# Layer 0 of an eight-core metaformer: projection, norm, routing and dispatch in one chunked stage, with results returned by accumulating scatters

**Trace summary.** The page is one execution under the profiler, slowest core; times in us unless marked ns, Lnnn a source line. Parts: engine busy times, 40 slices in busy tenths (PEclk is TensorE's granted clock), DMA queues, the critical chain, the costliest instruction groups (busy, mean ns, idle before and its releaser), DMA issues. The chain is left out here.

```text
span 1508.6 us, 48196 instructions; the slowest of 8 cores (1491.7 to 1508.6 us)
## 1 busy us (share of the span) xinstructions
PE 1245.5 (83%) x21159; PEld 957.1 (63%) x21159; DVE 883.0 (59%) x1587; ACT 809.5 (54%) x1333; POOL 773.4 (51%) x544
## 2 busy tenths in 40 slices
PE   5868999999999999996803999999538569698788
PEld 4533577867776776763503888888325368586566
DVE  3437877778787877813712454454136736455468
ACT  3312778788688888871412566666005626354134
POOL 3043479879787997973272000000634479950154
PEclk9976999999999999997755999999768879899779
DMA  3369122322322223101546677874213652621030
GB/s 116 96 160 258 40 67 91 106 68 71 93 82 91 70 90 106 65 36 38 190 159 227 217 277 262 285 280 159 85 52 92 191 125 64 136 61 31 1 98 31
DMA packets 96658, 179.83 MB, mean 119 GB/s; under 512 B 12880, under 2 KB 79584, under 8 KB 90816
## 3 DMA queue, kind: packets, MB, share of 16 engines
q1 hardware_dynamic: 89248, 112.78, 25.3%
q0 software_dynamic: 7200, 63.97, 12.2%
HBM read 130.60 MB, written 46.01 MB: 117 GB/s over the span
## 5 line engine op out<-in xcount | busy, mean ns | idle before, releaser
L957 DVE TENSOR_REDUCE part_max<-m_ps 128x1 f32<-128x512 f32 (+1 forms) x720 | 417.8, 632 | 121.4 <-PE m_ps L784 119.2
L930 ACT ACTIVATE prob<-s_ps 128x1024 f32<-128x1024 f32 x324 | 330.7, 1026 | 103.8 <-PE s_ps L803 102.6
L1040 POOL TENSOR_TENSOR prob<-prob 128x1024 f32<-128x1024 f32 x108 | 256.5, 2380 | 123.9 <-ACT prob L930 99.8
L784 PE MATMUL m_ps<-ks,qs 96*32 96x512 f16 (+1 forms) x2880 | 274.5, 375 | 14.9 <-DMA ks<-qk_scratch 12.1
L803 PE MATMUL s_ps<-qs,ks 128*32 128x256 f16 x5184 | 226.4, 276 | 17.7 <-ACT prob L930 9.0
L815 PE MATMUL acc_ps<-prob,vs 128*32 128x256 f32 x2592 | 223.5, 383 | 0.5 <-ACT taken_sb L868 0.3
L803 PEld LDWEIGHTS s_ps<-qs,ks 128*32 128x32 f16 x5184 | 170.1, 97 | 67.4 <-ACT prob L930 13.8
L784 PEld LDWEIGHTS m_ps<-ks,qs 96*32 96x32 f16 x2880 | 106.0, 98 | 55.5 <-DVE part_max L957 25.5
L1818 ACT ACTIVATE h<-h_ps,tile_bias 128x256 f32<-128x256 f32 (+1 forms) x208 | 88.0, 423 | 90.1 <-PE h_ps L155 60.9
L815 PEld LDWEIGHTS acc_ps<-prob,vs 128*32 128x32 f32 x2592 | 101.6, 111 | 47.3 <-ACT taken_sb L868 6.4
L1736 POOL DMA_INDIRECT w<-w_scratch,w_row x24 | 22.5, 939 | 210.6 <-PE y_ps L1797 203.7
(11 more groups left out here) (290 smaller groups left out, 2587.8 us busy)
## 6 DMA issues: line engine op xcount, KB each, us to landing
raw<-in_L_ffn_W SPq DMA_DIRECT2D x24, 1024.0 KB, 9.2
w_scratch<-parts SPq DMA_DIRECT2D x16, 1024.0 KB, 5.1
ks<-in_penalties SPq DMA_DIRECT2D x12, 504.0 KB
ks<-qk_scratch SPq DMA_DIRECT2D x9, 576.0 KB, 9.5
v_scratch<-v_tok SPq DMA_DIRECT2D x12, 384.0 KB, 2.5
rows<-x_sorted SPq DMA_DIRECT2D x17, 256.0 KB
y_sorted<-y SPq DMA_DIRECT2D x17, 256.0 KB, 4.7
w_in<-in_L_ffn_w SPq DMA_DIRECT2D x16, 256.0 KB, 3.0
```

The source lines that it names most:

```text
L784: mm = pe.matmul(m_ps[quarter * HD:(quarter + 1) * HD, n % BANKS, 0:size], qs[unit % Q_RING][0:3 * HD, h, first:first + HD], ks[unit // Q_ ...
L930: act.activation(prob[:, i % PROBS], s_ps[i % 2][:], ACT.Exp, scale=SCALE).then_inc(weighed, 1)
L957: dve.tensor_reduce(part_max[:, b, h * Q_TILES + tile, run:run + 1], m_ps[:, n % BANKS, 0:KEY_RUNS[run][1]], AX.X, ALU.max).then_inc(item_ ...
L1040: pool.tensor_tensor(prob2[:, pair % 2], prob[:, i % PROBS], prob[:, (i + 1) % PROBS], ALU.add).then_inc(paired, 1)
```

**Starting point.**

| what | value |
|---|---|
| device time, median of 3 (lowest to highest) | 1516.09 us (1512.14 to 1521.86) |
| span of the profiled execution, slowest core | 1508.6 us (cores 1491.7 to 1508.6) |
| PE busy (TensorE matmuls) | 1245.5 us, 83% |
| DVE busy (VectorE) | 883.0 us, 59% |
| ACT busy (ScalarE) | 809.5 us, 54% |
| POOL busy (GpSimd) | 773.4 us, 51% |
| DMA | 179.83 MB, mean 119 GB/s |

**Task.**

```python
x = x + L0_conv(_ln_c(x))          # ends in: out = einsum('oc,bchw->bohw', w_proj, out) + b_proj
t = _to_tokens(x)
t = t + L0_ffn(_ln_t(t))           # _ln_t: (v - mean) / sqrt(var + 1e-5)
x = _from_tokens(t, x)

def L0_ffn(x, Wr, br, ln_g, ln_b, W1, b1, W2, b2):
    logits = xt @ Wr + br
    probs = softmax(logits)
    top_p, top_idx = top_k(probs, 2)
    weights = top_p / top_p.sum(axis=-1, keepdims=True)
    xn = (xt - mu) * rsqrt(var + 1e-5)
    xe = xn[None] * ln_g[:, None] + ln_b[:, None]
    h = gelu(einsum('end,edh->enh', xe, W1) + b1[:, None], approximate=False)
    y = einsum('enh,ehd->end', h, W2) + b2[:, None]
    sel = take_along_axis(y_tok, top_idx[:, :, None], axis=1)
    return (weights[:, :, None] * sel).sum(axis=1)
# layer 1 (window attention, dense mixture of experts) is not touched
```

**Modification.** Projection, norm, routing and dispatch become one stage (`norm_route`) that goes through the tokens in 6 chunks of 384. Each chunk is projected, turned into rows by TensorE, normed per row, and routed by float32 products with the centred router weights. Chunks are taken in three batches of two: after each batch its tokens are ranked and its 12 scatters issued. A row's place is now its expert's region of 2,304 rows plus its rank there, which needs no knowledge of later tokens; a row also holds the token's expert weights and its number. The experts gather the rows of a tile by an indirect DMA (rows beyond an expert's count are read from spare rows), apply gain and shift on ScalarE with numbers that now travel in the weight block (b2, b1, gain and shift, 2.2 MB a block in all), weigh the result with the token's weight, and add it to a table in token order by an indirect DMA that accumulates. The table is cleared during the attention. The add-back (`add_rows`) reads that table in order, turns it and adds it. The gain is no longer multiplied into W1, and the second load of W1 and the bias made from it are gone.

```diff
+BATCHES = ((0, 1), (2, 3), (4, 5))
+COMB_AT = C
...
+def norm_route(core, x_cm, out_cm, w_proj, b_proj, wr, br, consts, norm_const, ident16, iota, eps5, eps_squared, x_region, tables, shared, w_dram, sems):
...
+            def outputs(c):
+                for m in range(CT):
+                    if c:
+                        pe.wait_ge(added, CT * (c - 1) + m + 1)
                     for k in range(CT):
+                        mm = pe.matmul(y_ps[:, m, 0:CH], w_proj[:, k, m * P:(m + 1) * P], out_cm[:, k, c * CH:(c + 1) * CH],
+                                       start=k == 0, stop=k == CT - 1)
+                    mm.then_inc(y_made, 1)
+
+            def turn(c):
+                b = batch_of[c]
+                pe.wait_ge(added, CT * (c + 1))
+                if c >= 2:
+                    pe.wait_ge(n_ready, c - 1)
+                for i in range(SUB):
+                    tok = slice(c * CH + i * P, c * CH + (i + 1) * P)
+                    for k in range(CT):
+                        mm = pe.matmul(normed(c, i)[:, k * P:(k + 1) * P], x_cm[:, k, tok], ident[:], start=True, stop=True)
                 mm.then_inc(turned, 1)
+                if c == 0:
+                    pe.wait_ge(wr_ready, 1)
+                if b >= 2:
+                    pe.wait_ge(slots_ready, b - 1)
+                for i in range(SUB):
+                    col = ((c - min(BATCHES[b])) * SUB + i) * E
+                    tok = slice(c * CH + i * P, c * CH + (i + 1) * P)
+                    for k in range(CT):
+                        mm = pe.matmul(lg_ps[:, b % 2, col:col + E], x_cm[:, k, tok], wr_c[:, k], start=k == 0, stop=k == CT - 1)
+                mm.then_inc(logged, 1)
+
...
+            outputs(0)
+            for c in range(NCH):
+                if c + 1 < NCH:
+                    outputs(c + 1)
+                turn(c)
+                for b in range(len(BATCHES) - 1):
+                    if last_of[b] == c - 1:
+                        ranks(b)
+            ranks(len(BATCHES) - 1)
...
         @block.scalar
         def _(act):
...
+            def roots(c):
+                tiles = slice(c * SUB, (c + 1) * SUB)
+                act.wait_ge(stats_ready, SUB * (c + 1))
+                act.activation(std[:, tiles, 0], mean_var[:, tiles, 1], ACT.Sqrt, scale=1.0 + EPS, bias=eps_squared[:, 0:1]).then_inc(rooted, 1)
+                act.activation(std[:, tiles, 1], mean_var[:, tiles, 1], ACT.Sqrt, bias=eps5[:, 0:1]).then_inc(rooted, 1)
+
+            def normalise(c):
+                act.wait_ge(norm_ready, c + 1)
+                if c >= 2:
+                    act.wait_ge(low_ready, c - 1)
+                for i in range(SUB):
+                    t = c * SUB + i
+                    act.activation(n32[:, c % 2, i], normed(c, i), ACT.Identity, scale=rstd[:, t, 0:1], bias=shift_back[:, t:t + 1])
+                    done = act.activation(halves16[:, t, 0:C], normed(c, i), ACT.Identity, scale=rstd[:, t, 0:1], bias=shift_back[:, t:t + 1])
+                done.then_inc(n_ready, 1)
+
+            act.activation(sqrt_set[:], eps5[:, 0:1], ACT.Sqrt).then_inc(sqrt_loaded, 1)
+            for c in range(NCH):
+                roots(c)
+                normalise(c)
+                for b in range(len(BATCHES)):
+                    if last_of[b] == c:
+                        act.wait_ge(odds_set, b + 1)
...
         @block.vector
         def _(dve):
...
+            def add(c):
+                for m in range(CT):
+                    dve.wait_ge(y_made, CT * c + m + 1)
+                    x = x_cm[:, m, c * CH:(c + 1) * CH]
+                    dve.scalar_tensor_tensor(out=x, in0=y_ps[:, m, 0:CH], scalar=b_proj[:, m:m + 1], in1=x,
+                                             op0=ALU.add, op1=ALU.add).then_inc(added, 1)
+
+            def stats(c):
+                dve.wait_ge(turned, c + 1)
+                if c:
+                    dve.wait_ge(stats_ready, SUB * c)
+                for i in range(SUB):
+                    dve.bn_stats(stat[:, i], normed(c, i)).then_inc(stat_made, 1)
+                for i in range(SUB):
+                    dve.wait_ge(stat_made, SUB * c + i + 1)
+                    dve.bn_aggr(mean_var[:, c * SUB + i], stat[:, i]).then_inc(stats_ready, 1)
+
+            def invert(c):
+                tiles = slice(c * SUB, (c + 1) * SUB)
+                dve.wait_ge(rooted, 2 * (c + 1))
+                dve.reciprocal(rstd[:, tiles], std[:, tiles]).then_inc(inverted, 1)
+                dve.wait_ge(inverted, c + 1)
+                dve.scalar_tensor_tensor(out=shift_back[:, tiles], in0=mean_var[:, tiles, 0], scalar=-1.0, in1=rstd[:, tiles, 0],
+                                         op0=ALU.mult, op1=ALU.mult).then_inc(norm_ready, 1)
+
+            def low(c):
+                tiles = slice(c * SUB, (c + 1) * SUB)
+                dve.wait_ge(n_ready, c + 1)
+                dve.tensor_tensor(halves16[:, tiles, C:2 * C], n32[:, c % 2], halves16[:, tiles, 0:C], ALU.subtract).then_inc(low_ready, 1)
+
...
+            def place_rows(b):
...
+                dve.tensor_copy(slot[:, :, tiles], slot32[:, :, tiles]).then_inc(slots_ready, 1)
...
+            for s in range(NCH + 2):
+                if s < NCH:
+                    add(s)
+                if 0 <= s - 1 < NCH:
+                    stats(s - 1)
+                if 0 <= s - 2:
+                    low(s - 2)
+                if 0 <= s - 1 < NCH:
+                    invert(s - 1)
+                for b in range(len(BATCHES)):
+                    if last_of[b] == s - 1:
+                        choose(b)
+                    if last_of[b] == s - 2:
+                        place_rows(b)
+                        note(b)
+            tile_owners()
+            tile_rows()
...
         @block.gpsimd
         def _(pool):
...
+            pool.iota(rows[:, :, TOKEN_AT:X_ROW].bitcast(I32), pattern=[[P, TT], [0, 1]], base=0, channel_multiplier=1).then_inc(tokens_set, 1)
+            pool.memset(spare[:], 0.0).then_inc(spare_clear, 1)
+            pool.wait_ge(spare_clear, 1)
+            pool.iota(spare[:, :, TOKEN_AT:X_ROW].bitcast(I32), pattern=[[P, 2], [0, 1]], base=N, channel_multiplier=1).then_inc(spare_set, 1)
+            pool.wait_ge(tokens_set, 1)
+            for b in range(len(BATCHES)):
+                pool.wait_ge(slots_ready, b + 1)
+                pool.wait_ge(notes_ready, b + 1)
+                pool.wait_ge(low_ready, last_of[b] + 1)
+                for t in range(tiles_of[b].start, tiles_of[b].stop):
+                    for s in range(2):
+                        pool.indirect_dma_start(x_region, bass.IndirectOffsetOnAxis(ap=slot[:, s, t:t + 1], axis=0),
+                                                rows[:, t].bitcast(I32), None).then_inc(scattered, 16)
+                    if t == W_TILE:
+                        pool.wait_ge(w_row_ready, 1)
+                        ask_block(pool, w, w_in, w_dram, w_row, 0)
+            for j in range(1, W_AHEAD):
+                ask_block(pool, w, w_in, w_dram, w_row, j)
+            pool.wait_ge(gather_ready, 1)
+            pool.wait_ge(spare_stored, 16)
             pool.wait_ge(scattered, 16 * 2 * TT)
+            for j in range(ROW_AHEAD):
+                ask_rows(pool, x_rows, rows_in, x_region, gather_row, j)
+
+
+def ask_block(pool, w, w_in, w_dram, w_row, j):
+
+    tile = TILE_ORDER[j]
+    pool.indirect_dma_start(w[j % W_RING][:], None, w_dram, bass.IndirectOffsetOnAxis(ap=w_row[:, tile:tile + 1], axis=0)
+                            ).then_inc(w_in[j % W_RING], 16)
+
+
+def ask_rows(pool, x_rows, rows_in, x_region, gather_row, j):
+
+    tile = TILE_ORDER[j]
+    for half in range(halves_of(j)):
+        pool.indirect_dma_start(x_rows[:, j % ROW_RING, half].bitcast(I32), None, x_region,
+                                bass.IndirectOffsetOnAxis(ap=gather_row[:, tile, half:half + 1], axis=0)).then_inc(rows_in[j % ROW_RING], 16)
+
+
...
+def sorted_experts(core, x_region, x_rows, rows_in, w, w_in, w_dram, tables, ident16, acc_dram, y_scattered):
...
+            ask_block(pool, w, w_in, w_dram, w_row, 2)
+            ask_rows(pool, x_rows, rows_in, x_region, gather_row, ROW_AHEAD)
+            ask_block(pool, w, w_in, w_dram, w_row, 3)
+            for j in range(TILES):
+                pool.wait_ge(y_ready, halves_before(j + 1))
+                pool.wait_ge(target_ready, j + 1)
+                if j:
+                    pool.wait_ge(y_scattered, 16 * halves_before(j))
+                for half in range(halves_of(j)):
+                    pool.indirect_dma_start(acc_dram, bass.IndirectOffsetOnAxis(ap=target[:, j % 2, half:half + 1], axis=0),
+                                            y[:, j % 2, half], None, compute_op=ALU.add).then_inc(y_scattered, 16)
                 if j + ROW_RING < TILES:
+                    pool.wait_ge(turned, j + 1)
+                    pool.wait_ge(parts_ready, j + 1)
```

(158 more changed lines are left out.)

549 lines of the change are left out of this document (213 added, 336 removed).

**Effect.** The kernel now needs 1.2% less time.

The kernel became faster, by much less than forecast: 1495.24 us (median; 1492.91 to 1496.95) after 1514.12 us before on the same chips. The ratio is 0.9878, with an interval of 0.984 to 0.9917. Run again on another chip, the changed kernel took 1495.36 us, ratio 0.9872 (0.9822 to 0.9921).

What follows compares the result with a forecast made beforehand. The prediction took TensorE as full in the expert tiles (19.8 of 20 us) and idle during the 45 us of scatters. Its terms summed as 1516 - 30 (stage) - 40 (add-back) + 15 (expert tiles) = 1461 us, range 1430 to 1500.

Steps and rivals of the forecast that it cites:

- the expert tiles: Expert tiles of layer 0: added ScalarE operations and GpSimd's single order of requests give back 15 us of 255.
- Accumulation as the rival: Expert tiles: accumulating scatters queued with weight blocks cost 4 us more per tile, 104 us, about 1550 us; slower chance 0.10.
- The stage ahead of the experts: Layer 0, end of attention to first expert products: chunked stage takes 98 us instead of 128, 30 us gained.
- Routing: Stage ahead of the experts: about 65 us from the start to the last routed chunk.
- The scatters left behind it: Stage ahead of the experts: with three batches of 12, only the last 15 us of scatters remain behind routing.
- The last term: Stage ahead of the experts: 18 us for the scatters' landing behind a weight block, the first gathers and the start.
- The add-back: After the expert tiles: reading 2.4 MB in order replaces 36 gathers, some 25 us instead of 65, 40 us gained.

**Why the prediction was wrong.**

The forecast was 1461 us from 1516, with 1430 to 1500 as the range; the kernel measured 1495.24 us from 1514.12 us. The direction was right and the time lies in the range, but the gain was forecast at 55 us and is 19. **The main cause is the expert tiles, which gave back 33 us (median of the cores, 250.5 to 283.4) where 15 had been forecast.** With the rows asked one step earlier in GpSimd's order they took 267.2 us. With gain and shift also applied earlier, and the scatters overwriting instead of accumulating, they took 252 to 254 us on the four cores that had no pauses (told below), so nearly the whole loss goes with these three edits together.

Point by point:

- **The expert tiles, forecast to give back 15 us.** The forecast named the parts rightly: four more ScalarE operations between one tile's GELUs and the next tile's products, one order of gathers, scatters and weight blocks on GpSimd, and fuller DMA engines. It mis-sized their sum, 15 against 33 us, and missed how they combine. The step that failed is this term, and in it the price of the one order on GpSimd, that is, how early each request is made. The kernel before fetched rows by SyncE as soon as a buffer was free. The changed kernel asks for the rows of tile j+4 only after the results of tile j are made and scattered, although their buffer was free a tile before, and TensorE turns tile j+4 just ahead of the products of tile j+3. That leaves about one tile of time, for two scatters of 1.6 us, two gathers of 1.0 us and a place behind a weight block. TensorE waited 19.3 us for rows on the slowest core, and these waits vanished when only the request was moved, which gave 16 us back (14 against a second profile of the changed kernel).
- **The other 17 us of this stretch.** Two things held it up, and either was enough to keep TensorE waiting. With the rows early and gain and shift where they were, after the eighth GELU of a tile, TensorE waited 15.0 us for x on core 1 and ScalarE for no weight block. With gain and shift moved to the fifth GELU too, ScalarE waited 22.0 us for the weight block that carries their numbers, TensorE still waited 12.9 us for x, and nothing more was won (266.9 us). Only when the scatters also overwrote did that wait end (0.6 and 1.8 us on two cores), and 11 to 20 us were won on the four cores without pauses. With overwriting alone TensorE went on waiting 14.7 us for x, so the late place of gain and shift is one of the two. The other is the late weight block. It was asked for 0.3 us after a tile's last output product before the change, and 5.2 us after it with the rows and gain and shift early, because it stands behind the scatter in GpSimd's order. From its request it took about as long to land, 9.9 to 11.5 us before and 10.8 to 11.6 us then (medians of the cores whose trace has it). Whether accumulation delayed the block more through the DMA engines or by holding GpSimd longer is open, and a kernel that asks for the block ahead of the scatter was not run.
- **Accumulation as the rival.** The forecast's way to a slower kernel was a price of 4 us a tile, for rows that are read and written in one queue with the weight blocks. A slower kernel had a chance of 0.10. Overwriting instead won 11 us when it was the only edit, and 11 to 20 us on top of the other two, so accumulation cost 0.4 to 0.8 us a tile over 26 tiles. That it acted through the queue, as the forecast had it, is not shown. The DMA share fell from 0.97 to 0.99 down to 0.76 to 0.81 at equal bytes per second, but the weight block landed only about 1 us sooner. The Trainium skill, DMA: Bandwidth & Descriptors, Rules for kernel authors, says that an accumulating DMA reads its destination and writes it later. The trace fits that: the DMA engines are busier at the same rate of bytes.
- **The stage ahead of the experts, forecast to gain 30 us (128 to 98).** It gained 24.7 us (124.1 to 99.4), and 26 to 32 us on the die where no engine paused (93.6 to 96.7 us). The sum was nearly right, its terms were not. Routing was not 65 us but 47 to 48, on the four cores without pauses and in the kernel with a single batch. The scatters left behind it were not 15 us but about 25: the chain of 36 scatters needs 46.6 us from its first, and the first batch was ready after 27 us, so the last scatter starts 74 us after the projection's first product, however fast the last chunk is routed. On the die without pauses the chunked stage is bound by GpSimd, which needs 1.27 us a scatter, not by TensorE or VectorE. The last term, 18 us to the first products, was 22 us to the first turning and some 4 more to the products, so two terms were too small and one too large, and that the sum came out near is luck.
- **Pauses on one die.** On cores 0 to 3 the stage took 102 to 108 us, since engines, VectorE above all, stood still for up to 15 us during the scatters, and the last 12 scatters then waited for VectorE. Nothing in the profile before foretold it. It cost the slowest core about 12 us (107.6 us against 93.6 to 96.7 on the other die).
- **The add-back, forecast to gain 40 us (65 to 25).** The mechanism was right: with one table read in order the additions are over in 8 us, where 36 gathers had taken 50. It gained 31 us as the median (61.4 to 30.4) and 41.7 us on the slowest core. That the latter meets the 40 is luck: with the same bounds this core's add-back had been 72.8 us and not 65, and became 31.1 and not 25. The term that was short is the start: from the last output product to the first turn 20.5 us passed on core 1 (1080.6 to 1101.1 us), for the last accumulating scatters to land, the next stage to start and the first chunk to arrive.
- **Layer 1, taken as unchanged.** It became 6 us longer (375.9 to 381.9 us as the median, 7.7 us on the slowest core), in all variants (378.4 to 381.8). Its source is not touched, and single cores differ by more than this from each other (373.5 to 379.2 us before, 378.8 to 391.5 after); 3.4 us of it lie in the main part of the window attention (155.1 to 158.5 us). No experiment was made on it, and its cause is open.

**What to carry to other kernels.**

When loads move from a queue of their own into the program of an engine that also stores results, count how many tiles of lead each request has, in that engine's order, before counting bytes: here one request placed behind a store cost some 16 us, and an edit that moved this request alone gave them back. Splitting a series of transfers into batches gains only the earlier start of the series when the issuing engine is its limit, so measure the pace of one and multiply. And a saved stage shows its worth only if the stretch after it keeps its pace: two stretches here gained 56 us and the stretch between them gave 33 back.

**What the runs showed of the hardware that was not expected.**

**Pauses of whole engines on one die while plain scatters are issued.** In the changed kernel, VectorE of core 1 did nothing from 724.8 to 739.8 us in the chunked stage, though the turned tokens in PSUM that it was to read had been written at 719.9 us. Its timeline (start, us, instruction, idle before):

```profile
724.61 0.21 DVE L1731 TENSOR_TENSOR rows<-picked,work 128x48 f32<-128x48 f32 x1
...
739.82 1.09 DVE L1663 BATCH_NORM_STATS2 stat<-t_ps 128x6 f32<-128x256 f32 x3 [15.01 <-remote]
```

GpSimd issued its scatters throughout this pause, one each 1.23 us, and then stood idle for 12 us (743 to 755 us) until VectorE had made the last ones ready. The four cores of one die have such pauses in each profile of a kernel with three batches, cores 0 to 3 in one profile and 4 to 7 in the six others; the other die has none, and neither has the kernel with one batch, where little else runs during the scatters. In the two kernels whose result scatters overwrite, pauses came in the expert tiles too, on the die that had them in the stage before, and cost it up to 60 us; accumulating scatters in the same place brought none above 4 us. Instruction supply does not explain the first pause. The Trainium skill, Runtime: NRT & Kernel Launch, Instruction fetch mechanics, says that instructions are fetched in blocks of 16 KiB through a DMA queue of the sequencer. By that rule a block would land as a pause ends, but between 712 and 750 us core 1 had packets of the scatters' queue alone, while its two queues of instructions have 210 packets in the whole trace (queue: packets, MB, share of 16 engines, from 712 to 750 us):

```profile
q0 software_dynamic: 1152, 3.26, 23.7%
```

The cause stays open; it was not isolated by an experiment.

**The price of accumulation.** An accumulating scatter of 128 rows of 1 KB holds GpSimd for 1.61 us against 1.0, and makes the DMA engines of the expert tiles busier, at a share of 0.97 to 0.99 against 0.76 to 0.81, at the same 270 to 286 GB/s (core 2, 840 to 880 us).
